# A macaron block on eight cores: three feature groups instead of two alternate between the two tiles, and h has eight slots instead of six

## The chip, the cores and the metric

One Trainium2 chip, all 8 cores, one launch. The metric is device time in microseconds (us) of the slowest core, from the runs of the kernel; the median stands for a kernel. Each core works alone: no core waits for another, and no data goes between them. The engines are named as the profile names them: PE (TensorE matmul), DVE (VectorE), ACT (ScalarE), POOL (GpSimd) and SP (SyncE, which issues all DMAs here).

## What is computed

A macaron block: half a mixture of experts (FFN), attention, half a mixture of experts again, each with a residual and on a normalised input. Cut to what matters:

```python
x = x + 0.5 * ffn(layernorm(x)); x = x + attn(layernorm(x)); x = x + 0.5 * ffn(layernorm(x))

def attn(x):                          # 16 heads of 16, one K and V head for all, causal
    q, k, v = x @ Wq, x @ Wk, x @ Wv
    return softmax(mask(q k^T / 4)) v @ Wo + bo

def ffn(x):                           # 32 experts of 96 features, the same weights in both FFNs
    probs = softmax(x @ gate_weight.T); top 8 of 32, normalised
    # the 4 lower ranks move to the most similar of the 4 upper ones where similarity >= 0.5
    combine = sum(one_hot(rerouted) * weights)
    for e in range(32):
        g, u = split(x @ wgu[e].T)
        y += (silu(g) * u) @ wd[e].T * combine[:, e]
```

The input is 4 batches of 256 rows of 256 columns, in float32.

## The kernel before, in words

A batch of 256 rows is two tiles of 128 rows. Each core owns one tile (OWN) and has the other half of its batch (OTHER) for the keys and values. So the first FFN runs for both tiles, and attention and the second FFN for the own tile alone.

The 32 x 96 features of the FFN are cut into six groups of 512 (g = 0 to 5; 16 features of each expert). A unit is one tile with one group, and the list `UNITS` (line 45) gives their order: units 0 to 11 belong to the first FFN, 12 to 17 to the second. `PAIRED` (line 44) says for how many groups the two tiles alternate; after them come the other groups of the own tile, then those of the other tile. With two paired groups the units are O0, X0, O1, X1, O2, O3, O4, O5, X2, X3, X4, X5 (O own, X other). `LAST_OWN` (line 48) is the unit behind which the own tile's sum is complete.

The weights come in 18 chunks of 512 KB, three for a group: two for the gate and up products, one for the down product. `LOADS` (line 130) is the order of the loads; loads 0 to 6 are the chunks (group, part) (0,0), (0,1), (1,0), (1,1), (0,2), (2,0), (2,1), load 7 is (1,2), 8 and 9 are (3,0) and (3,1), 10 is (2,2), 11 and 12 are (4,0) and (4,1), 13 is (3,2), 14 and 15 are (5,0) and (5,1), 16 and 17 are (4,2) and (5,2). Matmuls of float32 are made of parts: each matrix is split into a high part and a remainder, and a product is three passes. So each chunk needs a step W n on ACT (high part, `w_hi`, line 422 by its helper) and a step WL n (remainder, `w_lo = raw - w_hi`), on DVE (line 650) or POOL (line 383).

Every engine works through a list of steps written out by hand: `PE_STEPS`, `ACT_STEPS`, `DVE_STEPS`, `POOL_STEPS` (lines 71 to 101). An engine takes its list strictly in order, and a step waits on semaphores. The steps of a unit u:

- GU u a (a = 0, 1): six matmuls of 512 columns into one of three PSUM banks. It waits for the split of its chunk, and for the bank, which is free when DVE has done the h of three GU earlier (`hidden_done`, line 810). ACT then does Silu into h and DVE multiplies by the up half (line 664, "h"); units in `TANH_UNITS` (line 124) use Tanh and one more DVE instruction.
- CW u, on POOL (line 294): h times the router's weight of the row. It needs both halves of h and `cw` from the router. The h of unit u lies in slot u % `HR`; GU u 0 of ACT waits for TR u - HR before it writes there (line 456).
- TR u: four transposes of h into the only bank `tr`. It waits for CW u, and for `ht_ready` of u - 1 (line 821), for the bank has to be emptied first: ACT copies it (TR u, `ht_hi`), then DVE subtracts (TR u, `ht_lo`, line 670).
- DN u: twelve matmuls of the transposed h with the down weights, summed over units in the bank `dn`.

The router of the first FFN is R1a to R1f, R2a to R2x and R2c to R2g, mostly small DVE instructions; R2a and R2b are its jobs on PE. LNa, LNe, LNp, LNb are the layernorm; XT transposes its result; QV, KT, QT, SC, PT, PV, AT, OW are attention; XA adds a sum to x. FL n on PE is a number of bf16 matmuls, `FILLS[n]` (line 127), whose result nobody reads. `PADS` and `CONST` on POOL set constants; GW and WQ split the gate and the QKV weights.

Of the kernel before, what the change touches and what calls it, by code (L numbers as in the profile page):

```python
# [85 lines left out]
DVE_STEPS = steps("""
    LNa 0, LNe 0, LNb 0, LNa 1, LNe 1, XT 0, LNb 1, WL 0, XT 1, WL 1, RL 0, R1a 0, R1b 0, WL 2, R1c 0, R1d 0, GU 0 0, GU 0 1,
    R1e 0, R1f 0, WL 3, WL 4, GU 1 0, R2b 0 0, R2x 0 0, GU 1 1, R2b 0 1, GU 2 0, GU 2 1, R2x 0 1, GU 3 0, R2c 0, R2d 0, R2e 0,  # L90
    R2f 0, R2g 0, GU 3 1, WL 8, WL 9, GU 4 0, TR 0, GU 4 1, GU 5 0, WL 11, TR 1, WL 12, TR 2, WL 14, GU 5 1, WL 15, TR 3, GU 6 0,
    GU 6 1, TR 4, GU 7 0, TR 5, GU 7 1, WL 16, GU 8 0, TR 6, GU 8 1, WL 17, GU 9 0, TR 7, GU 9 1, TR 8, XA 0, LNa 2, LNe 2,
    LNb 2, GU 10 0, XT 2, GU 10 1, GU 11 0, QV 0, TR 9, KT 0, SC 0 0, GU 11 1, TR 10, SC 0 1, TR 11, XA 1, LNa 3, SC 0 2, SC 0 3,
    LNe 3, LNb 3, PV 0, XT 3, KT 1, SC 1 0, SC 1 1, SC 1 2, QV 1, PV 1, PT 1 0, SC 1 3, PT 1 1, PT 1 2, PT 1 3, NO 0, NO 1, OW,
    LNa 4, LNb 4, XT 4, RL 1, LNe 4, R1a 1, R1b 1, R1c 1, R1d 1, R1e 1, R1f 1, GU 12 0, GU 12 1, GU 13 0, R2b 1 0, R2x 1 0,
    GU 13 1, R2c 1, R2d 1, GU 14 0, GU 14 1, R2e 1, R2f 1, R2g 1, GU 15 0, GU 15 1, TR 12, GU 16 0, TR 13, GU 16 1, TR 14,
    GU 17 0, GU 17 1, TR 15, TR 16, TR 17, XA 2""")
# [865 lines left out]
```

## Time and profile before

| | us |
|---|---|
| median of 3 runs | 136.81 (136.78 to 136.94) |
| the profiled execution | 137.02 |
| its span, slowest core (core 6) | 135.2 (cores 134.6 to 135.2) |
| PE busy | 122.5 (91%) |
| DVE busy | 81.8 (60%) |
| ACT busy | 68.2 (50%) |
| POOL busy | 53.8 (40%) |

The span goes from the first to the last instruction of a core, in one execution taken with the profiler; the time of that execution holds the start and the end around it too. A busy time is the sum of the engine's instructions. That PE is busy does not say that it does something needed: fills count as busy. The chain of work that ended last is for 76% of the span PE and for 13% DVE. Weights are read at some 300 GB/s until about 37 us, and hardly any DMA runs after that.

### The profile page before, as it was taken

The numbers are of one execution on the slowest core, as the hardware profiler recorded it, in microseconds if no ns is written. First come the engines' busy times: TensorE is split into PE (matmuls) and PEld (weight loads), VectorE is DVE, ScalarE is ACT, GpSimd is POOL, SyncE is SP. The second block draws the span as 40 slices with busy tenths as digits, with TensorE's granted clock in tenths as the row PEclk, the third lists the DMA queues.
The fourth block names the chain that finished last, engine by engine and source line by source line (L and its number), as shares of the span: only waits on it lengthen the run. The fifth ranks groups of instructions, "written<-read, shape, count | busy, mean of one in ns | idle before, by whom it ended". The sixth has DMA issues, their size and how long they took to land.

```text
span 135.2 us, 2439 instructions; the slowest of 8 cores (134.6 to 135.2 us)
## 1 busy us (share of the span) xinstructions
PE 122.5 (91%) x882; PEld 99.2 (73%) x882; DVE 81.8 (60%) x190; ACT 68.2 (50%) x142; POOL 53.8 (40%) x70
## 2 busy tenths in 40 slices
PE   0399888999899999999999899999986999999992
PEld 0238565856799989898898787778735788888991
DVE  0645899899998637636622555386643788333331
ACT  3137795385686186341351997699311832443310
POOL 4331008529994994494130325163101000913300
DMA  5799999999810000000000000000000000000001
GB/s 86 161 336 306 308 343 281 286 379 357 220 66 0 0 5 2 0 0 0 7 0 0 0 0 5 0 0 5 5 0 0 0 2 0 0 7 0 0 0 39
DMA packets 3948, 10.84 MB, mean 80 GB/s; under 512 B 864, under 2 KB 1376, under 8 KB 3936
## 3 DMA queue, kind: packets, MB, share of 16 engines
q1 hardware_dynamic: 3936, 10.69, 26.1%
q8 instruction: 7, 0.11, 0.4%
q14 instruction: 5, 0.04, 0.1%
HBM read 10.55 MB, written 0.13 MB: 79 GB/s over the span
## 4 chain that ended last, share of the span: by engine, by line
PE 76%; DVE 13%; ACT 4%; issue 3%; DMA 2%; POOL 0%; DVEq 0%
PE gu L730 30%; PE dn L730 25%; PE job L730 9%; PE tr L823 6%; DVE w_lo L650 5%; PE job L887 3%; DMA x<-x_in 2%; PE job L770 1%; DVE h L664 1%; ACT L497 1%; ACT L468 1%; DVE cw L646 1%; ACT probs L497 1%; DVE stats L546 1%; PE job L865 1%
## 5 line engine op out<-in xcount | busy, mean ns | idle before, releaser
L294 POOL TENSOR_TENSOR h<-h,cw 128x512 f32<-128x512 f32 x18 | 23.6, 1327 | 33.4 <-DVE h L664 16.6
L730 PE MATMUL gu<-w_hi,xt_hi 128*128 128x512 f32 x72 | 30.2, 420 | 2.4 <-DVE h L664 2.3
L730 PE MATMUL gu<-w_lo,xt_hi 128*128 128x512 f32 x72 | 28.3, 393 | 0.0
L670 DVE TENSOR_TENSOR ht_lo<-tr,ht_hi 128x512 fp32r<-128x512 f32 x18 | 12.4, 690 | 20.0 <-ACT ht_hi L422 20.0
L730 PE MATMUL gu<-w_hi,xt_lo 128*128 128x512 f32 x72 | 22.5, 393 | 0.0
L422 ACT ACTIVATE ht_hi<-tr 128x512 fp32r<-128x512 f32 x18 | 10.8, 599 | 21.1 <-PE tr L823 21.1
L650 DVE TENSOR_TENSOR w_lo<-raw,w_hi 128x1024 fp32r<-128x1024 f32 x13 | 18.7, 1448 | 2.4 <-ACT w_hi L422 2.4
L422 ACT ACTIVATE w_hi<-raw 128x1024 fp32r<-128x1024 f32 x18 | 18.5, 1058 | 0.9 <-DMA raw<-weights 0.9
L730 PE MATMUL dn<-w_hi,ht_hi 128*128 128x256 f32 x72 | 18.8, 296 | 0.0
L730 PEld LDWEIGHTS gu<-w_hi,xt_hi 128*128 128x128 f32 x72 | 13.7, 190 | 5.9 <-DVE w_lo L650 1.9
L730 PE MATMUL dn<-w_lo,ht_hi 128*128 128x256 f32 x72 | 17.7, 278 | 0.0
L383 POOL TENSOR_TENSOR w_lo<-raw,w_hi 128x1024 fp32r<-128x1024 f32 x5 | 13.1, 2632 | 7.4 <-ACT w_hi L422 7.4
L730 PEld LDWEIGHTS gu<-w_hi,xt_lo 128*128 128x128 f32 x72 | 13.5, 188 | 3.1
L730 PEld LDWEIGHTS gu<-w_lo,xt_hi 128*128 128x128 f32 x72 | 13.7, 191 | 2.1
L730 PEld LDWEIGHTS dn<-w_lo,ht_hi 128*128 128x128 f32 x72 | 13.6, 189 | 0.1
L730 PEld LDWEIGHTS dn<-w_hi,ht_hi 128*128 128x128 f32 x72 | 13.5, 188 | 0.2
L730 PE MATMUL dn<-ident_b 128*128 128x512 bf16 x43 | 13.0, 445 | 0.0
L468 ACT ACTIVATE h<-gu 128x256 f32<-128x256 f32 x20 | 7.5, 385 | 7.9 <-PE gu L730 7.8
L730 PE MATMUL dn<-w_hi,ht_lo 128*128 128x256 f32 x72 | 11.4, 280 | 0.0
L823 PE MATMUL tr<-ident,h 128*128 128x128 f32 x72 | 10.9, 274 | 0.3
L468 ACT ACTIVATE h<-gu,rstd 128x256 f32<-128x256 f32 x12 | 5.7, 474 | 8.7 <-PE gu L730 8.7
L823 PEld LDWEIGHTS tr<-ident,h 128*128 128x128 f32 x72 | 8.5, 140 | 2.1 <-issue 0.6
(149 smaller groups left out, 184.8 us busy)
## 6 DMA issues: line engine op xcount, KB each, us to landing
raw<-weights SPq DMA_DIRECT2D x18, 512.0 KB, 14.4
raw_qvk<-qvk_w SPq DMA_DIRECT2D x1, 400.0 KB, 15.1
x<-x_in SPq DMA_DIRECT2D x2, 128.0 KB, 2.7
wo_sb<-wo SPq DMA_DIRECT2D x1, 256.0 KB, 15.7
bo_sb<-bo SPq DMA_DIRECT2D x1, 128.0 KB, 15.7
out_x<-x SPq DMA_DIRECT2D x1, 128.0 KB, 1.7
sim_bd<-sim SPq DMA_DIRECT2D x4, 4.0 KB, 6.6
gate_raw<-gate_t SPq DMA_DIRECT2D x1, 32.0 KB, 6.0
```

What stands on the lines that cost most here:

```text
L294: V.tensor_tensor(mine, mine, cw[:, t, :, None].to_broadcast([P, E, EF]), ALU.mult).then_inc(weighed, 1)
L383: V.tensor_tensor(w_lo[:, c, :], raw[:, c, :], w_hi[:, c, :].bitcast(f32), ALU.subtract)\
L422: return nc.scalar.activation(out_, in_, ACT.Copy, scale=scale)
L468: nc.scalar.activation(mine, gates, ACT.Silu, scale=rstd[:, t:t + 1] if late else 1.0).then_inc(gate_done, 1)
L497: ins = nc.scalar.activation(probs[:, c % 2, a, :], job_bank(step)[:, a * P:(a + 1) * P], ACT.Exp, bias=neg_max[:, t, HB * c + a:HB * c + ...
L546: link(V.bn_stats(stats[:, t, :], x[:, t, :]))
L646: V.tensor_reduce(cw[:, 0:nt, :], prod8.rearrange("p i k e -> p i e k"), AX, ALU.add).then_inc(cw_ready, 1)
L650: V.tensor_tensor(w_lo[:, c, :], raw[:, c, :], w_hi[:, c, :].bitcast(f32), ALU.subtract)\
L670: V.tensor_tensor(ht_lo[:, n % 2, :], tr_bank[:, 0:FC * P], ht_hi[:, n % 2, :].bitcast(f32), ALU.subtract).then_inc(ht_ready, 1)
L730: return nc.tensor.matmul(out_, lhs, rhs, start=start, stop=stop, **kw)
L823: ins = nc.tensor.transpose(tr_bank[:, j * P:(j + 1) * P], h[:, n % HR, j * P:(j + 1) * P], ident[:])
L887: ins = nc.tensor.transpose(dst[:, a * P:(a + 1) * P], probs[:, c % 2, a, :], ident[:])
```

## The change

Three groups are paired instead of two. The units of the first FFN are then O0, X0, O1, X1, O2, X2, O3, O4, O5, X3, X4, X5, and `LAST_OWN` is unit 8 instead of 7. h has eight slots instead of six. The order of the loads stays. All four step lists are written anew, and the numbers of fills too: 48 in place of 49. Tanh is used for one unit instead of two. On PE, GU 4 1 now follows GU 4 0 directly, and fills stand on both sides of GU 5 0 and TR 0. On DVE, WL 9 and WL 11 stand between GU 4 1 and TR 1; WL 16 and WL 17 have gone to POOL. On POOL, WL 7 stands behind CW 2 instead of CW 3, PADS at the head, XA 0 (x + bo) late in attention. The diff, without the parts of the lists that only repeat this:

```diff
-HR = 6
+HR = 8
-PAIRED = 2
+PAIRED = 3
 PE_STEPS
-    XT 0, FL 0, XT 1, GU 0 0, RL 0, GU 0 1, GU 1 0, GU 1 1, R2a 0, GU 2 0, R2b 0 1, R2b 0 0, GU 2 1, GU 3 0, GU 3 1, GU 4 0,
-    FL 1, FL 2, GU 4 1, FL 3, TR 0, GU 5 0, GU 5 1, TR 1, DN 0, GU 6 0, TR 2, DN 1, GU 6 1, DN 2, TR 3, GU 7 0, DN 3, TR 4,
-    GU 7 1, GU 8 0, TR 5, DN 4, DN 5, TR 6, GU 8 1, GU 9 0, TR 7, GU 9 1, DN 6, TR 8, DN 7, GU 10 0, TR 9, GU 10 1, XT 2,
-    GU 11 0, QV 0, KT 0, GU 11 1, QT 1, QT 0, DN 8, DN 9, SC 0 0, TR 10, SC 0 1, DN 10, TR 11, PT 0 0, DN 11, PT 0 1, SC 0 2,
-    SC 0 3, FL 4, PV 0 0, PV 0 1, XT 3, PT 0 2, KT 1, FL 6, PT 0 3, SC 1 0, SC 1 1, SC 1 2, QV 1, FL 7, PV 0 2, PT 1 0, PV 0 3,
-    SC 1 3, PT 1 1, FL 10, PT 1 2, PV 1 0, PV 1 1, PT 1 3, FL 12, PV 1 2, PV 1 3, FL 13, AT 0, AT 1, OW 0, OW 1, FL 16, XT 4,
+    XT 0, FL 0, XT 1, GU 0 0, RL 0, GU 0 1, GU 1 0, R2a 0, GU 1 1, R2b 0 1, R2b 0 0, GU 2 0, GU 2 1, GU 3 0, GU 3 1, GU 4 0,
+    GU 4 1, FL 1, GU 5 0, TR 0, FL 2, FL 3, GU 5 1, TR 1, GU 6 0, DN 0, TR 2, DN 1, GU 6 1, TR 3, DN 2, GU 7 0, TR 4, GU 7 1,
+    DN 3, GU 8 0, TR 5, DN 4, DN 5, TR 6, GU 8 1, GU 9 0, TR 7, DN 6, GU 9 1, TR 8, DN 7, DN 8, GU 10 0, TR 9, GU 10 1, XT 2,
+    GU 11 0, QV 0, KT 0, GU 11 1, QT 1, QT 0, DN 9, SC 0 0, TR 10, SC 0 1, DN 10, TR 11, PT 0 0, DN 11, PT 0 1, SC 0 2, SC 0 3,
+    PV 0 0, FL 4, PV 0 1, XT 3, PT 0 2, KT 1, FL 6, PT 0 3, SC 1 0, SC 1 1, SC 1 2, PV 0 2, FL 7, QV 1, PT 1 0, PV 0 3, SC 1 3,
+    FL 10, PT 1 1, PT 1 2, PV 1 0, PV 1 1, PT 1 3, FL 12, PV 1 2, PV 1 3, FL 13, AT 0, AT 1, OW 0, OW 1, FL 16, XT 4, RL 1,
...
 ACT_STEPS
-    XT 0, GW, W 0, W 1, XT 1, W 2, RL 0, GU 0 0, GU 0 1, W 3, W 4, GU 1 0, GU 1 1, R2a 0, W 5, W 6, GU 2 0, GU 2 1, GU 3 0,
-    GU 3 1, W 7, GU 4 0, W 8, W 9, TR 0, GU 4 1, W 10, GU 5 0, W 11, TR 1, W 12, W 13, GU 5 1, TR 2, W 14, W 15, GU 6 0, GU 6 1,
+    XT 0, W 0, GW, W 1, XT 1, W 2, RL 0, GU 0 0, GU 0 1, W 3, R2a 0, W 4, GU 1 0, GU 1 1, W 5, GU 2 0, W 6, GU 2 1, GU 3 0, W 7,
+    W 8, GU 3 1, W 9, GU 4 0, GU 4 1, GU 5 0, TR 0, W 10, W 11, TR 1, W 12, GU 5 1, TR 2, W 13, W 14, GU 6 0, TR 3, W 15, WQ,
...
 DVE_STEPS
-    LNa 0, LNe 0, LNb 0, LNa 1, LNe 1, XT 0, LNb 1, WL 0, XT 1, WL 1, RL 0, R1a 0, R1b 0, WL 2, R1c 0, R1d 0, GU 0 0, GU 0 1,
-    R1e 0, R1f 0, WL 3, WL 4, GU 1 0, R2b 0 0, R2x 0 0, GU 1 1, R2b 0 1, GU 2 0, GU 2 1, R2x 0 1, GU 3 0, R2c 0, R2d 0, R2e 0,
-    R2f 0, R2g 0, GU 3 1, WL 8, WL 9, GU 4 0, TR 0, GU 4 1, GU 5 0, WL 11, TR 1, WL 12, TR 2, WL 14, GU 5 1, WL 15, TR 3, GU 6 0,
-    GU 6 1, TR 4, GU 7 0, TR 5, GU 7 1, WL 16, GU 8 0, TR 6, GU 8 1, WL 17, GU 9 0, TR 7, GU 9 1, TR 8, XA 0, LNa 2, LNe 2,
+    LNa 0, LNe 0, LNb 0, LNa 1, LNe 1, XT 0, LNb 1, WL 0, XT 1, WL 1, RL 0, R1a 0, R1b 0, R1c 0, R1d 0, R1e 0, WL 2, GU 0 0,
+    GU 0 1, WL 3, R1f 0, WL 4, GU 1 0, GU 1 1, R2b 0 0, GU 2 0, R2x 0 0, GU 2 1, R2b 0 1, R2x 0 1, GU 3 0, R2c 0, R2d 0, R2e 0,
+    R2f 0, R2g 0, GU 3 1, WL 8, GU 4 0, TR 0, GU 4 1, WL 9, WL 11, TR 1, GU 5 0, TR 2, WL 12, GU 5 1, TR 3, GU 6 0, WL 14,
+    GU 6 1, GU 7 0, TR 4, TR 5, GU 7 1, WL 15, GU 8 0, TR 6, GU 8 1, TR 7, GU 9 0, GU 9 1, TR 8, XA 0, LNa 2, LNe 2, LNb 2,
...
-    R2f 1, R2g 1, GU 15 0, GU 15 1, TR 12, GU 16 0, TR 13, GU 16 1, TR 14, GU 17 0, GU 17 1, TR 15, TR 16, TR 17, XA 2
+    GU 13 1, R2d 1, GU 14 0, R2e 1, R2f 1, GU 14 1, R2g 1, GU 15 0, GU 15 1, GU 16 0, TR 12, TR 13, GU 16 1, TR 14, TR 15,
+    GU 17 0, GU 17 1, TR 16, TR 17, XA 2
 POOL_STEPS
-    LNp 0, LNp 1, ATC, GW, CONST, WL 5, WL 6, CW 0, CW 1, CW 2, CW 3, WL 7, PADS, CW 4, CW 5, WL 10, WL 13, CW 6, CW 7, CW 8, WQ,
-    CW 9, XA 0, LNp 2, CW 10, QV 0, CW 11, PT 0 0, PT 0 1, LNp 3, PT 0 2, CS 0, PT 0 3, QV 1, CM 0, CS 1, CM 1, LNp 4, CW 12,
+    LNp 0, LNp 1, PADS, ATC, GW, CONST, WL 5, WL 6, CW 0, CW 1, CW 2, WL 7, CW 3, CW 4, CW 5, WL 10, CW 6, WL 13, CW 7, WL 16,
+    CW 8, WL 17, CW 9, WQ, LNp 2, CW 10, CW 11, QV 0, PT 0 0, PT 0 1, LNp 3, PT 0 2, CS 0, PT 0 3, QV 1, CS 1, XA 0, CM 0, CM 1,
...
-TANH_UNITS = [6, 10]
+TANH_UNITS = [9]
-FILLS = {0: 11, 1: 2, 2: 10, 3: 0, 4: 5, 6: 3, 7: 4, 10: 2, 12: 4, 13: 2, 16: 6, 17: 0}
+FILLS = {0: 11, 1: 8, 2: 1, 3: 3, 4: 3, 6: 3, 7: 4, 10: 1, 12: 4, 13: 2, 16: 8, 17: 0}
```

## Rows read from the trace of the kernel before

**Rows 1.** The page, part 1: busy us, share of the span, instructions.

```profile
PE 122.5 (91%) x882; PEld 99.2 (73%) x882; DVE 81.8 (60%) x190; ACT 68.2 (50%) x142; POOL 53.8 (40%) x70
```

**Rows 2.** Windows: stretch, length; PE, PEld, DVE, ACT, POOL; clock, DMA share, GB/s.

```profile
30.00:35.00 5.00, 4.24 (x21) 3.21 (x20) 5.00 (x6) 2.89 (x5) 5.00 (x4) 1.00 0.98 338
```

**Rows 3.** Chain of work that ended last: start, us, what (29 to 34 us).

```profile
29.47 0.33 DVE h L664
29.80 3.96 DVE w_lo L650 x2
33.76 0.34 DVE h L664
```

**Rows 4.** Timeline of PE, 21 to 41 us: start, us, what, idle before.

```profile
21.53 0.47 PE L730 MATMUL gu<-w_hi,xt_hi 128*128 128x512 f32 x1 [0.58 <-DVE h L664]
...
26.09 0.39 PE L730 MATMUL gu<-w_hi,xt_hi 128*128 128x512 f32 x1
...
27.48 2.76 PE L730 MATMUL dn<-ident_b 128*128 128x512 bf16 x12
29.90 0.58 PE L730 MATMUL gu<-w_hi,xt_hi 128*128 128x512 f32 x1
...
31.47 0.60 PE L823 MATMUL tr<-ident,h 128*128 128x128 f32 x4
...
34.24 0.47 PE L730 MATMUL gu<-w_hi,xt_hi 128*128 128x512 f32 x1 [0.76 <-DVE h L664]
...
40.79 0.40 PE L730 MATMUL gu<-w_hi,xt_hi 128*128 128x512 f32 x1
```

**Rows 5.** Timeline of DVE, 20 to 41 us.

```profile
20.98 0.41 DVE L664 SCALAR_TENSOR_TENSOR h<-h,gu 128x256 f32<-128x256 f32 x1
...
25.66 0.18 DVE L628 TENSOR_REDUCE best<-cand 128x8 f32<-128x32 f32 x1
...
35.28 1.51 DVE L650 TENSOR_TENSOR w_lo<-raw,w_hi 128x1024 fp32r<-128x1024 f32 x1
36.97 0.69 DVE L670 TENSOR_TENSOR ht_lo<-tr,ht_hi 128x512 fp32r<-128x512 f32 x1 [0.19 <-ACT ht_hi L422]
37.91 2.23 DVE L650 TENSOR_TENSOR w_lo<-raw,w_hi 128x1024 fp32r<-128x1024 f32 x1 [0.25 <-ACT w_hi L422]
```

**Rows 6.** Timeline of POOL, 20 to 60 us.

```profile
20.75 4.92 POOL L383 TENSOR_TENSOR w_lo<-raw,w_hi 128x1024 fp32r<-128x1024 f32 x2 [7.37 <-ACT w_hi L422]
...
30.64 2.04 POOL L294 TENSOR_TENSOR h<-h,cw 128x512 f32<-128x512 f32 x1
...
34.65 1.06 POOL L294 TENSOR_TENSOR h<-h,cw 128x512 f32<-128x512 f32 x1
35.66 3.39 POOL L383 TENSOR_TENSOR w_lo<-raw,w_hi 128x1024 fp32r<-128x1024 f32 x1
...
58.20 1.91 POOL L387 TENSOR_TENSOR wqvk_lo<-raw_qvk,wqvk_hi 128x800 fp32r<-128x800 f32 x1
```

**Rows 7.** Timeline of ACT, at 32 us.

```profile
32.11 0.60 ACT L422 ACTIVATE ht_hi<-tr 128x512 fp32r<-128x512 f32 x1 [2.15 <-PE tr L823]
```

**Rows 8.** Timeline of DVE and PE, 83 to 85 us.

```profile
83.49 0.41 DVE L561 TENSOR_SCALAR xn<-x,mv,rstd 128x256 f32<-128x256 f32 x1 [0.74 <-POOL rstd L370]
...
84.20 0.42 PE L770 MATMUL job<-ident,xn 128*128 128x128 f32 x2
```

**Rows 9.** Timeline of PE, 99 to 102 us.

```profile
99.98 1.46 PE L730 MATMUL tr<-ident_b 128*128 128x512 bf16 x6
101.89 0.41 PE L770 MATMUL job<-ident,xn 128*128 128x128 f32 x2 [0.45 <-DVE xn L558]
```

**Rows 10.** Timeline of DVE and PE, 126 to 130 us.

```profile
126.22 0.69 DVE L670 TENSOR_TENSOR ht_lo<-tr,ht_hi 128x512 fp32r<-128x512 f32 x1 [0.66 <-ACT ht_hi L422]
...
129.19 0.63 PE L823 MATMUL tr<-ident,h 128*128 128x128 f32 x4
```

**Rows 11.** Timeline of PE, 5 to 11 us.

```profile
5.89 4.90 PE L730 MATMUL dn<-ident_b 128*128 128x512 bf16 x11
```

More of the change, by code:

```diff
@@ L76 @@
-    SC 0 3, FL 4, PV 0 0, PV 0 1, XT 3, PT 0 2, KT 1, FL 6, PT 0 3, SC 1 0, SC 1 1, SC 1 2, QV 1, FL 7, PV 0 2, PT 1 0, PV 0 3,
-    SC 1 3, PT 1 1, FL 10, PT 1 2, PV 1 0, PV 1 1, PT 1 3, FL 12, PV 1 2, PV 1 3, FL 13, AT 0, AT 1, OW 0, OW 1, FL 16, XT 4,
-    RL 1, GU 12 0, GU 12 1, R2a 1, GU 13 0, R2b 1 0, GU 13 1, FL 17, GU 14 0, GU 14 1, GU 15 0, GU 15 1, GU 16 0, TR 12, GU 16 1,
+    XT 0, FL 0, XT 1, GU 0 0, RL 0, GU 0 1, GU 1 0, R2a 0, GU 1 1, R2b 0 1, R2b 0 0, GU 2 0, GU 2 1, GU 3 0, GU 3 1, GU 4 0,
@@ L79 @@
+    FL 10, PT 1 1, PT 1 2, PV 1 0, PV 1 1, PT 1 3, FL 12, PV 1 2, PV 1 3, FL 13, AT 0, AT 1, OW 0, OW 1, FL 16, XT 4, RL 1,
+    GU 12 0, GU 12 1, R2a 1, GU 13 0, R2b 1 0, GU 13 1, GU 14 0, GU 14 1, FL 17, GU 15 0, GU 15 1, GU 16 0, TR 12, GU 16 1,
     GU 17 0, TR 13, DN 12, GU 17 1, TR 14, DN 13, TR 15, DN 14, TR 16, DN 15, TR 17, DN 16, DN 17""")
 ACT_STEPS = steps("""
-    XT 0, GW, W 0, W 1, XT 1, W 2, RL 0, GU 0 0, GU 0 1, W 3, W 4, GU 1 0, GU 1 1, R2a 0, W 5, W 6, GU 2 0, GU 2 1, GU 3 0,
@@ L82 @@
-    GU 3 1, W 7, GU 4 0, W 8, W 9, TR 0, GU 4 1, W 10, GU 5 0, W 11, TR 1, W 12, W 13, GU 5 1, TR 2, W 14, W 15, GU 6 0, GU 6 1,
-    TR 3, TR 4, GU 7 0, GU 7 1, W 16, WQ, TR 5, W 17, GU 8 0, TR 6, GU 8 1, TR 7, GU 9 0, GU 9 1, TR 8, GU 10 0, GU 10 1, XT 2,
-    GU 11 0, QV 0, GU 11 1, KT 0, TR 9, QT 1, QT 0, TR 10, SC 0 0, TR 11, SC 0 1, PT 0 0, PT 0 1, SC 0 2, SC 0 3, XT 3, KT 1,
-    PT 0 2, PT 0 3, SC 1 0, CM 0, SC 1 1, PT 1 0, SC 1 2, PT 1 1, SC 1 3, CM 1, PT 1 2, PT 1 3, AT 0, AT 1, XT 4, RL 1, GU 12 0,
@@ L86 @@
-    R2a 1, GU 12 1, GU 13 0, GU 13 1, GU 14 0, GU 14 1, GU 15 0, GU 15 1, TR 12, GU 16 0, GU 16 1, GU 17 0, TR 13, GU 17 1,
+    XT 0, W 0, GW, W 1, XT 1, W 2, RL 0, GU 0 0, GU 0 1, W 3, R2a 0, W 4, GU 1 0, GU 1 1, W 5, GU 2 0, W 6, GU 2 1, GU 3 0, W 7,
+    W 8, GU 3 1, W 9, GU 4 0, GU 4 1, GU 5 0, TR 0, W 10, W 11, TR 1, W 12, GU 5 1, TR 2, W 13, W 14, GU 6 0, TR 3, W 15, WQ,
+    W 16, TR 4, GU 6 1, GU 7 0, TR 5, GU 7 1, GU 8 0, TR 6, GU 8 1, W 17, TR 7, GU 9 0, GU 9 1, TR 8, GU 10 0, GU 10 1, TR 9,
@@ L87 @@
+    XT 2, QV 0, GU 11 0, KT 0, QT 1, QT 0, GU 11 1, TR 10, SC 0 0, TR 11, SC 0 1, PT 0 0, PT 0 1, SC 0 2, SC 0 3, XT 3, PT 0 2,
+    KT 1, PT 0 3, SC 1 0, CM 0, SC 1 1, PT 1 0, SC 1 2, PT 1 1, SC 1 3, PT 1 2, PT 1 3, CM 1, AT 0, AT 1, XT 4, RL 1, GU 12 0,
+    GU 12 1, R2a 1, GU 13 0, GU 13 1, GU 14 0, GU 14 1, GU 15 0, GU 15 1, GU 16 0, TR 12, TR 13, GU 16 1, GU 17 0, GU 17 1,
     TR 14, TR 15, TR 16, TR 17""")
 DVE_STEPS = steps("""
-    LNa 0, LNe 0, LNb 0, LNa 1, LNe 1, XT 0, LNb 1, WL 0, XT 1, WL 1, RL 0, R1a 0, R1b 0, WL 2, R1c 0, R1d 0, GU 0 0, GU 0 1,
@@ L90 @@
-    R1e 0, R1f 0, WL 3, WL 4, GU 1 0, R2b 0 0, R2x 0 0, GU 1 1, R2b 0 1, GU 2 0, GU 2 1, R2x 0 1, GU 3 0, R2c 0, R2d 0, R2e 0,
-    R2f 0, R2g 0, GU 3 1, WL 8, WL 9, GU 4 0, TR 0, GU 4 1, GU 5 0, WL 11, TR 1, WL 12, TR 2, WL 14, GU 5 1, WL 15, TR 3, GU 6 0,
-    GU 6 1, TR 4, GU 7 0, TR 5, GU 7 1, WL 16, GU 8 0, TR 6, GU 8 1, WL 17, GU 9 0, TR 7, GU 9 1, TR 8, XA 0, LNa 2, LNe 2,
-    LNb 2, GU 10 0, XT 2, GU 10 1, GU 11 0, QV 0, TR 9, KT 0, SC 0 0, GU 11 1, TR 10, SC 0 1, TR 11, XA 1, LNa 3, SC 0 2, SC 0 3,
@@ L94 @@
[L94 to L97, printed above, removed]
+    LNa 0, LNe 0, LNb 0, LNa 1, LNe 1, XT 0, LNb 1, WL 0, XT 1, WL 1, RL 0, R1a 0, R1b 0, R1c 0, R1d 0, R1e 0, WL 2, GU 0 0,
@@ new lines @@
+    GU 0 1, WL 3, R1f 0, WL 4, GU 1 0, GU 1 1, R2b 0 0, GU 2 0, R2x 0 0, GU 2 1, R2b 0 1, R2x 0 1, GU 3 0, R2c 0, R2d 0, R2e 0,
+    R2f 0, R2g 0, GU 3 1, WL 8, GU 4 0, TR 0, GU 4 1, WL 9, WL 11, TR 1, GU 5 0, TR 2, WL 12, GU 5 1, TR 3, GU 6 0, WL 14,
+    GU 6 1, GU 7 0, TR 4, TR 5, GU 7 1, WL 15, GU 8 0, TR 6, GU 8 1, TR 7, GU 9 0, GU 9 1, TR 8, XA 0, LNa 2, LNe 2, LNb 2,
+    GU 10 0, XT 2, TR 9, QV 0, GU 10 1, GU 11 0, KT 0, SC 0 0, GU 11 1, TR 10, SC 0 1, TR 11, XA 1, LNa 3, SC 0 2, SC 0 3, LNe 3,
@@ L98 @@
+    LNb 3, PV 0, XT 3, KT 1, SC 1 0, SC 1 1, SC 1 2, QV 1, PV 1, PT 1 0, SC 1 3, PT 1 1, PT 1 2, PT 1 3, NO 0, NO 1, OW, LNa 4,
+    LNb 4, XT 4, LNe 4, RL 1, R1a 1, R1b 1, R1c 1, R1d 1, R1e 1, R1f 1, GU 12 0, GU 12 1, R2b 1 0, GU 13 0, R2x 1 0, R2c 1,
+    GU 13 1, R2d 1, GU 14 0, R2e 1, R2f 1, GU 14 1, R2g 1, GU 15 0, GU 15 1, GU 16 0, TR 12, TR 13, GU 16 1, TR 14, TR 15,
+    GU 17 0, GU 17 1, TR 16, TR 17, XA 2""")
 POOL_STEPS = steps("""
-    LNp 0, LNp 1, ATC, GW, CONST, WL 5, WL 6, CW 0, CW 1, CW 2, CW 3, WL 7, PADS, CW 4, CW 5, WL 10, WL 13, CW 6, CW 7, CW 8, WQ,
@@ L100 @@
-    CW 9, XA 0, LNp 2, CW 10, QV 0, CW 11, PT 0 0, PT 0 1, LNp 3, PT 0 2, CS 0, PT 0 3, QV 1, CM 0, CS 1, CM 1, LNp 4, CW 12,
-    CW 13, CW 14, CW 15, CW 16, CW 17""")
+    LNp 0, LNp 1, PADS, ATC, GW, CONST, WL 5, WL 6, CW 0, CW 1, CW 2, WL 7, CW 3, CW 4, CW 5, WL 10, CW 6, WL 13, CW 7, WL 16,
+    CW 8, WL 17, CW 9, WQ, LNp 2, CW 10, CW 11, QV 0, PT 0 0, PT 0 1, LNp 3, PT 0 2, CS 0, PT 0 3, QV 1, CS 1, XA 0, CM 0, CM 1,
+    LNp 4, CW 12, CW 13, CW 14, CW 15, CW 16, CW 17""")
 JOBS = ("XT", "RL", "R2a", "R2b", "QV", "KT", "QT", "SC", "PT", "PV", "AT")
```

## The prediction

> **What bounds the kernel now.** I read the busy line of the page first: TensorE (PE) is busy 122.5 of 135.2 us [rows 1], so the time is PE's work plus the places where PE waits or is handed fills, matmuls whose result nobody reads. So the second view was PE's timeline, read for idle notes and for fill rows. It is solid from about 36 to 74 us. In front of that it is not: 12 fills stand at 27.48 [rows 4], and a wait of 0.76 us at 34.24 that ends with a VectorE (DVE) h. The third view, the chain of waits, says what sets that stretch: from 29.47 to 34.10 it runs over DVE alone, an h, two w_lo splits in 3.96 us, another h [rows 3], and DVE is busy 5.00 of the 5 us from 30 to 35 [rows 2]. The stage from the router to about 36 us is bound by the order of DVE's queue; behind it PE is the bound until attention, where fills cover waits again.
>
> Why did two splits take 3.96 us? That is the row on which the rest hangs. The split of load 11 on DVE started at 35.28 and took 1.51, while GpSimd (POOL) was weighing h until 35.66 [rows 5, 6]: it ended 1.1 us after POOL was done. POOL's own split (load 7) started at 35.66 and took 3.39: it ended 2.3 us after the DVE split was done at 36.79. DVE's next split started at 37.91, took 2.23, and ended 1.1 us after POOL's had ended at 39.05 [rows 5, 6]. Each waits for the other to the end of its instruction, then runs at full speed; and while DVE had its two splits, CW 1 of POOL took 2.04 from 30.64, against 1.06 for the one at 34.65 that came first, so the two engines took turns [rows 3, 6]. An ht_lo, one operand of which lies in PSUM, took its usual 0.69 in the middle of POOL's split [rows 5].
>
> **The change part by part.** Unit 5 is now the other tile's group 2, not the own tile's group 3. So 12 GU jobs, not 10, can run on the first six gate-and-up chunks, and the splits of loads 8 and 9 are wanted one unit later.
>
> *To GU 2 1.* On PE, R2a and both R2b move ahead of GU 2 0; on DVE, R1c to R1e go ahead of WL 2, and WL 3 has to wait for ACT's copy 3, which comes only after two Silu. I put DVE's h of GU 1 0 0.1 later than its 20.98 [rows 5], so GU 2 1 starts at 21.62, not 21.53 [rows 4]; bounds -0.1 and +0.3.
>
> *To GU 5 1.* Five GU follow at 1.39 each (26.09 to 27.48) [rows 4]: 6.95, to 28.6. Their weights are there: POOL's splits of loads 5 and 6 ended at 25.67 [rows 6] and come some 0.2 later, while GU 4 1 would start at 27.2. FL 1 is 8 fills at 0.20 (12 from 27.48 to 29.90) [rows 4]: 1.6, to 30.2. GU 5 0 takes 1.57 (29.90 to 31.47), TR 0 starts at 31.8 and takes 0.36, FL 2 and FL 3 are four fills, 0.8, to 32.95; GU 5 1 ends at 34.5. It waits for h of GU 4 0, which comes 0.33 after the split of load 8, at 32.1: covered by the fills. Before, GU 5 1 started at 34.24 and was done at 35.7 [rows 4]. The same work lies behind PE there: **1.2 us gained** so far. The fills cancel, 12 in each.
>
> *DVE and POOL from 29.5 on.* R2c starts at 25.74 where it started at 25.66 [rows 5], so the router is done at 29.55 (29.47) [rows 3] and POOL's CW 0 starts at 29.70. It holds for 1.0 us, to 30.7; WL 8 on DVE has come by then and runs 1.1 (35.66 to 36.79), to 31.8; CW 1 and CW 2 take 1.0 each (34.65 to 35.66) and end at 33.75 [rows 5, 6]. Now the lists differ: POOL goes straight on to WL 7, before CW 3. DVE meanwhile has h of GU 4 0 (to 32.1), then must do TR 0, whose ht_hi starts on ACT 0.64 behind TR 0's start (31.47 to 32.11) and takes 0.60 [rows 4, 7]: 33.05. ht_lo 0.61, h of GU 4 1 0.33: WL 9 comes at 34.0, 0.25 us behind WL 7. By the rows above it stands until WL 7 is through, 2.4 us (20.75: two in 4.92) [rows 6]: 36.15. WL 9 ends at 37.25; CW 3, which has queued, runs to 38.2; WL 11 to 39.3; only then comes the ht_lo of TR 1, 0.69, at 39.9 [rows 5]. TR 2 on PE needs it, for they share one PSUM bank.
>
> PE, after GU 5 1 (34.5), has TR 1 0.4, GU 6 0 1.4, DN 0 1.4, so it stands before TR 2 at 37.7 and waits to 40.05: **2.3 us, without fills.** TR 2 and DN 1 take 1.9; GU 6 1 starts at 41.9. It started at 40.79 behind the same work [rows 4]: **+1.1 us**. Bounds: if DVE came first, WL 9 would be done at 35.1, WL 7 at 37.5, WL 11 at 38.6, TR 2 at 39.3, GU 6 1 at 41.2: +0.4. The two arrivals move together, since GU 5 0 waits for the h that follows the router on DVE: a later router moves WL 7 and, from 0.15 us on, WL 9 too. So POOL stays first, by 0.1 at least, and I take +1.1.
>
> This is where a rule of the Trainium skill is worth weighing. SBUF — State Buffer, Who interferes with whom, says that a VectorE instruction with two SBUF inputs and a GpSimd instruction that reads SBUF exclude each other for a whole instruction, the first to issue winning, and that they do not share a bandwidth. By that rule the sum is the +1.1 above; the trace agrees (1.51, 3.39 and 2.23 us).
>
> *Behind 42 us.* Loads 16 and 17 go from DVE to POOL, two splits of 2.4. At the same durations POOL has WL 10 done at 46.9, CW 6 (after its h) 49.7, WL 13 52.2, CW 7 (after its h, and DVE's WL 15) 55.5, WL 16 57.9, CW 8 58.9, WL 17 61.3 for DN 8 at 63, CW 9 62.9 and WQ, 1.9 [rows 6], 64.8, ahead of LNp 2, whose variance comes at 65.4. So 0; without these 0.6 us, XT 2 and all of attention would come later by the excess. The own tile's last DN is now DN 8, so XA 0 comes one DN (1.4) later and one DN fewer stands between QT and SC: 0 in sum, as the scores then need qs just when DN 9 ends. One pair of tanh steps less on DVE: off the path. No DMA is moved. Eight h slots: GU 6 waited for TR 0 only in name, done at 32 for a use at 35: 0.
>
> *Attention.* FL 4 goes from 5 fills to 3 and behind PV 0 0, FL 10 from 2 to 1. XT 3 can't start before xn, done at 83.90, plus 0.14: 0.16 ahead of its 84.20 [rows 8]. Behind it PV 0 3 waits for POOL's p_lo, as before, so that some 0.25 of FL 4's two fills comes through at SC 1 3. The fill less at FL 10 does not add to it: PV 1 1 waits for the p_lo of PT 1 1, which comes 0.3 earlier. Bounds 0 and -0.6 (three fills); I take **-0.3**. FL 16 has 8 fills for 6: the idle 0.45 before XT 4 at 101.89 takes the 0.4 [rows 9]: 0, at most +0.1.
>
> *Last stage.* LNe 4 is earlier, while PE has GU work without a gap: 0. DVE does TR 15 before both h of unit 17: 126.22 + 0.61 + 0.86 = 127.7, CW 17 done at 128.85, for TR 17 at 129.19 [rows 10]: 0 with 0.2 to spare.
>
> *The start.* PADS, and ACT's copy 0 before GW, lie under FL 0, whose 11 fills stay (5.89 to 10.79) [rows 11]: 0.
>
> Sum: +1.1 - 0.3 = +0.8. The profiled execution goes from 137.02 to 137.8 (span 135.2 to 136.0); it lies 0.2 above the median of the runs, 136.81, so I forecast 137.6.
>
> **The rivals.** *Half the wait* (0.20). WL 9 gets ahead of WL 7, or WL 11 of CW 3 (TR 2 at 39.1 to 39.3): +0.2 to +0.4 before attention's -0.3, so 136.8. For it: the lead is 0.25 us out of sums over 8 us. Against it: the dependence above.
>
> *The gain stays* (0.12): faster. If WL 9 and WL 11 ran beside WL 7 as if alone (1.1 each from 34.0), TR 1's ht_lo would be done at 36.9, before PE asks at 37.7, and PE would keep the 1.2 us: 136.81 - 1.2 - 0.3 = 135.3. It decides as soon as WL 11 is done before 37.0. Against it: three collisions in the trace, all with a full wait.
>
> *The clock falls* (0.08). The wait of 2.3 us has no fills. The first 11 fills of the run took 0.44 us each, behind an idle PE [rows 11], twice the 0.20 of later: the 1.2 GHz level, for some 4.7 us, read off the fills, as the granted clock is recorded as full. The same again would cost half of that, 2.3: 140.0. Against it: the wait of 0.76 us [rows 4] left the granted clock of its stretch at full [rows 2], though it was shorter.
>
> *A second collision* (0.05), WL 14 behind WL 10 at about 45 us or POOL late for LNp 2: +0.6 more, 138.2.
>
> **How the numbers follow.** Forecast 0.55 (alone 137.3 to 138.0, the bounds of attention), the rivals as given. 0.2% is 0.27 us, about what can be told from no change, so "same" is 136.54 to 137.08. Faster: the kept gain 0.12 and a quarter of the half wait, 0.17. Same: the rest of the half wait, and a little of the forecast, 0.18. Slower 0.65. The range leaves out the kept gain and the fallen clock, 0.20: 136.5 (half wait, attention at its better end) to 138.5 (second collision and its spread).
>
> **What would show it.** GU 5 1 done near 34.5, over 1 us earlier than before; a DVE w_lo of more than 3 us that starts near 34 beside a POOL w_lo of 2.4; TR 2 with idle of about 2.3 before it, put down to DVE ht_lo; GU 6 1 near 41.9; XA 0 at about 64.3. I am wrong if POOL's WL 7 and DVE's WL 9 do not meet, if TR 2 waits under 1 us, or if a step behind 42 us waits that I have at zero.

## The result, and the profile after the change

The kernel after the change takes **139.08 us**, median of 4 runs (138.94 to 139.40), against 136.81 before: ratio 1.0168 [1.0149, 1.0186], or 2.27 us more. The forecast was 137.6 with a range up to 138.5, so the sign was right and the size was not. Ratios, spans and counts of cores below leave out executions in which one die took over 1% longer than the other at a lower clock, or which took over 1.5% longer than the fastest of the same kernel, except where all are named.

The first view to read is the span and mean granted TensorE clock of each core, of the kernel after:

```profile
core 0: 136.1 us, clock 1.000
core 1: 137.6 us, clock 0.988
core 2: 135.3 us, clock 1.000
core 3: 136.0 us, clock 1.000
core 4: 135.2 us, clock 1.000
core 5: 137.1 us, clock 0.988
core 6: 136.5 us, clock 0.988
core 7: 137.1 us, clock 0.988
```

There are two groups, and they don't follow the dies. The cores at full clock took 135.65 us on average, those at 0.988 took 137.08. In the four runs 18 of 32 spans have a clock below 0.995 (so "fallen" in what follows), on other cores each time. Over the four runs the full-clock cores average 135.79 us; before the change the average was 134.75. So the cores that keep their clock lose **1.0 us**, and about half of the cores lose some 1.1 us more (136.93 on average). The time is that of the slowest core, so the second loss is in every run.

Busy time of the whole page, against [rows 1], and PE and its clock in 40 slices; the page is that of core 1, a core of the second group:

```profile
PE 123.0 (89%) x881; PEld 100.4 (73%) x881; DVE 79.5 (58%) x186; ACT 68.2 (50%) x142; POOL 57.9 (42%) x72
PE   0598797999949999999999989999988999999992
PEclk9999999999987999999999999999999999999999
```

PE has hardly more to do than before. Its deepest hole once the work has begun is the 4 in the twelfth slice (38 to 41 us), and that slice and the next, to 45 us, are the only ones whose clock digit is below 9. The profiled execution took 139.4, with a span of 137.6. The chain of waits of core 1 answers to [rows 3]:

```profile
33.77 5.20 DVE w_lo L650 x2
38.97 0.61 DVE ht_lo L670
...
39.71 0.90 PE tr L823 x4
40.62 2.56 PE dn L730 x12
43.18 1.52 PE gu L730 x6
44.69 0.44 PE tr L823 x4
45.13 1.43 PE dn L730 x12
```

Two splits on DVE, 5.2 us, then the ht_lo of TR 1, and only then TR 2. TR 2 takes 0.90 and DN 1 2.56; the next TR and DN take 0.44 and 1.43. PE's timeline on core 1, against [rows 4]:

```profile
34.16 0.60 PE L823 MATMUL tr<-ident,h 128*128 128x128 f32 x4
...
39.71 0.90 PE L823 MATMUL tr<-ident,h 128*128 128x128 f32 x4 [2.16 <-DVE ht_lo L670]
...
42.98 0.57 PE L730 MATMUL gu<-w_hi,xt_hi 128*128 128x512 f32 x1
```

GU 5 1 is done where TR 1 starts, at 34.16, against about 35.7 before; over the eight cores TR 1 starts at 33.75 on average, against 35.12. TR 2 starts at 39.71 behind an idle of 2.16. Core 0 has the same wait at the same place, and its clock stays full:

```profile
39.83 0.63 PE L823 MATMUL tr<-ident,h 128*128 128x128 f32 x4 [2.12 <-DVE ht_lo L670]
41.70 0.40 PE L730 MATMUL gu<-w_hi,xt_hi 128*128 128x512 f32 x1
```

From TR 2 to GU 6 1 it is 1.87 us on core 0 and 3.27 on core 1. To XT 3, in attention, it is 45.08 to 45.09 us from TR 2 on the four cores at full clock and 46.64 to 46.72 on the other four: the fall costs a core 1.6 us. (The spans of the two groups differ by less, as the cores also differ in when they come to TR 2, from 38.67 to 39.83.) The windows from 35 to 45 us of core 1, with the columns of [rows 2]:

```profile
35.00:40.00 5.00, 2.84 (x20) 2.46 (x20) 4.89 (x4) 1.62 (x3) 4.88 (x3) 0.99 0.39 108
40.00:45.00 5.00, 5.00 (x27) 4.67 (x26) 2.15 (x3) 2.76 (x4) 1.48 (x2) 0.67 0.00 0
```

and of core 0:

```profile
35.00:40.00 5.00, 2.88 (x20) 2.50 (x19) 5.00 (x4) 1.76 (x3) 5.00 (x3) 1.00 0.37 84
40.00:45.00 5.00, 5.00 (x39) 4.69 (x38) 2.81 (x6) 4.04 (x6) 1.64 (x2) 1.00 0.00 0
```

Both PEs are busy 2.8 to 2.9 of the 5 us that hold the wait. In the next 5 us core 1 is granted 0.67 and has 27 matmuls where core 0 has 39. Between full and half speed, 0.67 of 5 us is a stretch of 3.3 us at the 1.2 GHz level.

What DVE and POOL did on core 1 answers to [rows 5, 6]. DVE's timeline (the first row is the first of the two splits alone, the second takes both together):

```profile
33.68 3.29 DVE L650 TENSOR_TENSOR w_lo<-raw,w_hi 128x1024 fp32r<-128x1024 f32 x1
33.68 5.29 DVE L650 TENSOR_TENSOR w_lo<-raw,w_hi 128x1024 fp32r<-128x1024 f32 x2
```

POOL's:

```profile
32.46 1.06 POOL L294 TENSOR_TENSOR h<-h,cw 128x512 f32<-128x512 f32 x1
33.48 2.41 POOL L383 TENSOR_TENSOR w_lo<-raw,w_hi 128x1024 fp32r<-128x1024 f32 x1
35.84 4.05 POOL L294 TENSOR_TENSOR h<-h,cw 128x512 f32<-128x512 f32 x2
```

WL 7 on POOL starts at 33.48 and takes its 2.41; WL 9 on DVE arrives 0.20 later and ends at 36.97, 1.08 behind POOL's end; CW 3 and WL 11 then take turns, and the ht_lo is out at 39.6, as the chain has it.

Attention shows on PE of core 0, from XT 3 to AT 0, against [rows 8]:

```profile
84.91 0.41 PE L770 MATMUL job<-ident,xn 128*128 128x128 f32 x2
...
92.87 0.39 PE L730 MATMUL dn<-ident_b 128*128 128x512 bf16 x1
93.09 1.04 PE L887 MATMUL job<-ident,probs 128*128 128x128 f32 x8
...
98.83 0.27 PE L907 MATMUL job<-ident,attn 128*128 128x128 f32 x1
```

Its xn starts at 84.35, so XT 3 follows 0.56 behind it; on the same core before, 0.71 (82.86 and 83.57). From XT 3 to AT 0 it is now 13.92 us; before, 13.75 (83.57 to 97.32). XT 4 on core 1 answers to [rows 9]: eight fills stand where six did, and the idle of 0.45 is gone.

```profile
102.34 1.89 PE L730 MATMUL tr<-ident_b 128*128 128x512 bf16 x8
104.25 0.41 PE L770 MATMUL job<-ident,xn 128*128 128x128 f32 x2
```

From DVE's sum behind the output projection (line 725, at 100.18 before and 102.54 after) to the end of the span it is 35.0 us before and 35.1 after, so the last stage [rows 10] is unchanged.

### The profile page after: what moved, and what is told of

It reads as the page before. It is cut to its first block, busy times and chain, and to the rows that moved or that the text cites. A ratio compares the mean times of both kernels' runs of the same rounds, so it can differ in the third digit from the quotient of the medians.

```text
span 137.6 us, 2432 instructions; the slowest of 8 cores (135.2 to 137.6 us)
## 1 busy us (share of the span) xinstructions
PE 123.0 (89%) x881; PEld 100.4 (73%) x881; DVE 79.5 (58%) x186; ACT 68.2 (50%) x142; POOL 57.9 (42%) x72
## 4 chain that ended last, share of the span: by engine, by line
PE 72%; DVE 10%; ACT 6%; DMA 5%; issue 3%; SPq 1%; POOL 0%; DVEq 0%
PE gu L730 32%; PE dn L730 21%; PE job L730 8%; PE tr L823 6%; DVE w_lo L650 6%; DMA raw<-weights 5%; PE job L887 2%; PE tr L730 2%; ACT w_hi L422 1%; DVE ht_lo L670 1%; ACT L497 1%; ACT L468 1%; ACT ht_hi L422 1%; PE job L770 1%; ACT probs L497 1%
## 5 line engine op out<-in xcount | busy, mean ns | idle before, releaser
L294 POOL TENSOR_TENSOR h<-h,cw 128x512 f32<-128x512 f32 x18 | 22.7, 1275 | 40.2 <-DVE h L664 25.4
L383 POOL TENSOR_TENSOR w_lo<-raw,w_hi 128x1024 fp32r<-128x1024 f32 x7 | 17.0, 2436 | 7.6 <-ACT w_hi L422 7.6
L730 PE MATMUL dn<-w_hi,ht_hi 128*128 128x256 f32 x72 | 19.6, 306 | 0.0
L650 DVE TENSOR_TENSOR w_lo<-raw,w_hi 128x1024 fp32r<-128x1024 f32 x11 | 17.1, 1565 | 2.4 <-ACT w_hi L422 2.4
L730 PE MATMUL dn<-w_lo,ht_hi 128*128 128x256 f32 x72 | 18.4, 286 | 0.0
L730 PEld LDWEIGHTS dn<-w_hi,ht_hi 128*128 128x128 f32 x72 | 14.1, 196 | 0.2
L730 PEld LDWEIGHTS dn<-w_lo,ht_hi 128*128 128x128 f32 x72 | 14.2, 197 | 0.1
L468 ACT ACTIVATE h<-gu 128x256 f32<-128x256 f32 x22 | 8.0, 385 | 11.2 <-PE gu L730 11.2
L730 PE MATMUL dn<-ident_b 128*128 128x512 bf16 x40 | 11.9, 434 | 0.0
L730 PEld LDWEIGHTS dn<-w_hi,ht_lo 128*128 128x128 f32 x72 | 10.1, 196 | 0.0
```

What stands on the lines that cost most here:

```text
L383: V.tensor_tensor(w_lo[:, c, :], raw[:, c, :], w_hi[:, c, :].bitcast(f32), ALU.subtract)\
L468: nc.scalar.activation(mine, gates, ACT.Silu, scale=rstd[:, t:t + 1] if late else 1.0).then_inc(gate_done, 1)
L650: V.tensor_tensor(w_lo[:, c, :], raw[:, c, :], w_hi[:, c, :].bitcast(f32), ALU.subtract)\
```

## The experiments

The first theory to test was: the wait of 2.16 us costs about 1 us (what the change gained earlier is set against it), and the clock that falls behind it costs the other 1.2. The rivals: the loss comes from the order of the units as such, from the eight h slots, or from cores that disturb each other. Ratios below are to the kernel before, at 137.02 us beside e1 to e4 and 137.26 beside e5 to e8. Spans of cores are means over the runs compared; the kernel before stands at 134.75 in the first set and 134.77 in the second, with none of its cores fallen in the executions compared. Over all its 26 executions beside these runs 3 of 208 spans are fallen (clock 0.975 to 0.988, spans of 137.6 to 138.1).

### e1: nine fills in the wait

```diff
-    GU 6 0, DN 0, TR 2, DN 1,
+    GU 6 0, DN 0, FL 20, TR 2, DN 1,
-FILLS = {..., 16: 8, 17: 0}
+FILLS = {..., 16: 8, 17: 0, 20: 9}
-dst = dn_bank if n < FILLS_AFTER_ATTENTION else tr_bank
+dst = job_banks[0] if n == 20 else dn_bank if n < FILLS_AFTER_ATTENTION else tr_bank
...
-if n >= FILLS_AFTER_ATTENTION:
+if n == 20:
+    drained(pe, ("R2a", 0))
+elif n >= FILLS_AFTER_ATTENTION:
```

> The changed kernel with nine fills (0.21 us each, 1.9 us) put before TR 2 on PE, into a PSUM bank that is free there. Theory 1 (TR 2 waits for DVE, and the bare wait lets the clock fall on some cores): TR 2 starts no earlier, near 39.7 us, but every core shows a granted clock of 1.00; the slowest core loses the 1.4 us of the fallen clock, spans of 135.2 to 136.1 on all cores, median about 137.7. Theory 2 (the clock falls for another reason than the bare wait, or on some cores by chance): clocks of 0.988 again on about half of the cores, median about 139.1.

Measured: 138.35 us, ratio 1.0077 [1.0054, 1.0100]; mean span 135.74; none of 72 spans in nine runs is below full clock. PE's timeline on core 4:

```profile
37.45 2.12 PE L730 MATMUL job<-ident_b 128*128 128x512 bf16 x9
39.73 0.63 PE L825 MATMUL tr<-ident,h 128*128 128x128 f32 x4 [0.16 <-DVE ht_lo L670]
```

and its window behind that:

```profile
40.00:45.00 5.00, 5.00 (x39) 4.70 (x38) 2.90 (x5) 4.14 (x6) 1.74 (x2) 1.00 0.00 0
```

TR 2 starts 5.52 us behind TR 1 (34.21), as it does without the fills (34.31 and 39.83 on core 0), so the fills shorten nothing. Full clock is granted on every core, and the mean span is that of the full-clock cores of the kernel after (135.79). The loss in time splits into 1.05 us for the order with its wait (0.0077 of 137; 0.7 to 1.4 by the interval) and some 1.2 for the clock (2.27 less 1.05).

### e7: five fills in the same place

e1, with

```diff
-FILLS = {..., 20: 9}
+FILLS = {..., 20: 5}
```

> The changed kernel with five fills before TR 2 where nine held the clock on all cores: 1.1 us of the wait are bare. Theory 1a (the clock falls by the length of the bare wait, and 1.1 us is too short): all clocks 1.00, median as with nine fills, 0.8% above before. Theory 1b (any bare wait in this place will do): clocks of 0.988 on some cores, median 1.6% above before.

Measured: 138.04 us, ratio 1.0060 [1.0037, 1.0083]; mean span 135.63; none of 48 spans below full clock. PE on core 6:

```profile
40.96 0.63 PE L825 MATMUL tr<-ident,h 128*128 128x128 f32 x4 [1.02 <-DVE ht_lo L670]
```

A bare wait of 1.02 us is left, and the clock holds. The intervals of e1 and e7 overlap, so four fills more or less make no difference that could be told.

### e3: the kernel before, with its own wait laid bare

```diff
-FILLS = {0: 11, 1: 2, 2: 10, 3: 0,
+FILLS = {0: 11, 1: 0, 2: 0, 3: 0,
```

> The kernel before with its twelve fills of FL 1 and FL 2 taken out: PE then has a bare wait of some 2.3 us before TR 0 (about 28.9 to 31.2), where it had fills. No step is later for it. Theory 1 (a bare wait of this size lets the clock fall on some cores): clocks below 1.00 on some cores, windows with a low clock behind 31 us, and about 1.4 us more on those, median about 138.2. Theory 2 (the clock falls for another reason): all clocks 1.00 and the median of before, 136.8.

Measured: 138.57 us, ratio 1.0107 [1.0072, 1.0141]. PE's timeline of core 2, in the one run of the five compared whose cores were all granted full clock:

```profile
30.71 0.63 PE L823 MATMUL tr<-ident,h 128*128 128x128 f32 x4 [1.80 <-POOL h L294]
31.70 0.50 PE L730 MATMUL gu<-w_hi,xt_hi 128*128 128x512 f32 x1 [0.36 <-DVE w_lo L650]
34.12 0.47 PE L730 MATMUL gu<-w_hi,xt_hi 128*128 128x512 f32 x1 [0.77 <-DVE h L664]
```

The spans and clocks of that run and of another of the five, as listed by core:

```
136.94 us: 134.7 134.2 135.2 134.8 134.8 134.6 134.8 134.3   clock 1.000 on all
138.57 us: 134.6 136.8 134.7 134.4 134.8 134.8 134.3 135.8   clock 0.988 on core 1, 0.987 on core 7, 1.000 elsewhere
```

Nothing of the change is in this kernel, and 8 of 40 spans are below full clock (17 of 56 over all seven runs); they average 136.44. The 32 at full clock average 134.69, as the kernel before does. So a bare wait in place of fills costs nothing by itself where the clock holds (the run of 136.94), and about 1.75 us on a core where it falls. The fall belongs to the bare wait and not to the order of the change. The six cores beside the two fallen ones of the second list stand at 134.3 to 134.8, so a core that falls does not hold up the others. The only trace kept of this kernel is of the run at full clock, so behind which of its waits the clock fell is not seen.

### e2: DVE's splits moved behind the copies that PE waits for

```diff
-    GU 4 1, WL 9, WL 11, TR 1, GU 5 0, TR 2, WL 12, GU 5 1, TR 3,
+    GU 4 1, TR 1, GU 5 0, WL 9, TR 2, WL 11, GU 5 1, WL 12, TR 3,
```

> The changed kernel with two splits moved on DVE alone: WL 9 and WL 11 go behind TR 1 and GU 5 0 (WL 9 ahead of TR 2, WL 11 behind it, WL 12 behind GU 5 1). Theory 1 (the splits that stand behind POOL's split hold up TR 1, and that alone makes the change slow): TR 1's ht_lo runs near 35.5 us, TR 2 starts near 37.5 without a wait, GU 6 1 near 39.4, all clocks 1.00, median about 135.4, which is faster than both kernels. Theory 3 (the new unit order costs by itself, as the own tile is done one unit later): the wait goes, but the median stays at or above 136.8.

Measured: 136.25 us, ratio 0.9902 [0.9859, 0.9944]; mean span 133.32; no span below full clock. DVE's timeline on core 4, which runs about 1 us behind the next core (its TR 0 is at 32.42, that of the others at 30.12 to 31.43):

```profile
36.37 0.69 DVE L670 TENSOR_TENSOR ht_lo<-tr,ht_hi 128x512 fp32r<-128x512 f32 x1 [1.67 <-ACT ht_hi L422]
...
37.31 1.60 DVE L650 TENSOR_TENSOR w_lo<-raw,w_hi 128x1024 fp32r<-128x1024 f32 x1
```

and PE's:

```profile
38.34 0.60 PE L823 MATMUL tr<-ident,h 128*128 128x128 f32 x4
```

DVE now idles 1.67 us before the ht_lo of TR 1, which is waiting for ACT and no longer behind a split; WL 9 comes when POOL's WL 7 is through and takes 1.60, not 3.29. TR 2 has no idle note. Nothing was taken from any engine; three splits of one queue changed places, and by the ratio the kernel is 1.3 us faster than before the change [0.8, 1.9]. Against the change as it stood the mean span is 3.1 us less (136.43 over all its cores). So the order of the units isn't what loses; it brings 133.32 against 134.75, **1.4 us, once DVE's queue doesn't give it back**.

### e4: POOL's step only writes

```diff
-V.tensor_tensor(w_lo[:, c, :], raw[:, c, :], w_hi[:, c, :].bitcast(f32), ALU.subtract)...
+if n == 7:
+    link(V.memset(w_lo[:, c, :].bitcast(f32), 0.0))
+    V.memset(w_lo[:, c, :].bitcast(f32), 0.0).then_inc(w_by_pool, 1)
+else:
+    V.tensor_tensor(w_lo[:, c, :], raw[:, c, :], w_hi[:, c, :].bitcast(f32), ALU.subtract)...
```

> The changed kernel in which POOL's split of load 7 is left out: two memsets of its target, which read no SBUF, stand in its place (about 2 us of POOL for 2.4), so the remainder part of group 1's down weights is zero. Theory 1 (the two engines exclude each other while both read SBUF): DVE's WL 9 and WL 11 start near 33.7 us and take 1.2 and at most 1.7, TR 2 starts near 37.5 without a wait, clocks 1.00, median about 135.4. The rival (DVE's two splits are late for another reason, such as ACT's copies or the loads, or POOL's being busy as such): they take 5.3 us again, median about 139.

Measured: 135.71 us, ratio 0.9888 [0.9847, 0.9929]; mean span 133.22; no span below full clock. POOL's timeline on core 5:

```profile
33.55 0.95 POOL L384 MEMSET w_lo<- 128x1024 f32 x1
34.56 0.95 POOL L385 MEMSET w_lo<- 128x1024 f32 x1
35.48 1.57 POOL L294 TENSOR_TENSOR h<-h,cw 128x512 f32<-128x512 f32 x1
```

DVE's:

```profile
33.78 2.35 DVE L654 TENSOR_TENSOR w_lo<-raw,w_hi 128x1024 fp32r<-128x1024 f32 x2
36.05 0.68 DVE L674 TENSOR_TENSOR ht_lo<-tr,ht_hi 128x512 fp32r<-128x512 f32 x1
```

DVE keeps the changed kernel's order, and POOL is there first and occupied from 33.55 to 35.5, 1.96 us in place of the 2.41 that WL 7 takes. But DVE's two splits go through side by side with the memsets, 2.35 us for both in place of 5.29, and the wait before TR 2 is gone. As soon as POOL reads again (the weighing at 35.48) it is POOL that is held, 1.57 in place of 1.06. What makes DVE stand is that POOL's instruction *reads*, not that POOL is busy or came first. The Trainium skill says the same (SBUF — State Buffer, Who interferes with whom): a VectorE instruction with two SBUF inputs contends with a GpSimd instruction that reads SBUF, and not with one that only writes it.

### e5: the fill behind PT 1 1

e2, and in addition:

```diff
-    FL 10, PT 1 1, PT 1 2,
+    PT 1 1, FL 10, PT 1 2,
```

> The kernel of the two moved splits, with FL 10 (one fill) put back behind PT 1 1. In the changed kernel PT 1 1 came 0.15 us later within attention than in the one before, and PV 1 1 behind it waited for its p_lo. Theory: the fill ahead of PT 1 1 is what ate the 0.15 us that XT 3 and PT 1 0 had gained; with it behind, PT 1 3 comes some 0.15 to 0.25 us earlier behind XT 3, and the median is 0.15 to 0.25 below the two moved splits alone (135.2 beside a before of 136.9). Rival: ACT's exponentials bound the chain, and PT 1 3 stays where it is; the same median.

Measured: 135.28 us, ratio 0.9853 [0.9820, 0.9886]; mean span 133.01, which is 0.31 less than e2 (the intervals of the two ratios overlap); 0.18 of it shows in the stretch below. PE on core 0:

```profile
82.49 0.41 PE L770 MATMUL job<-ident,xn 128*128 128x128 f32 x2
...
90.44 0.66 PE L887 MATMUL job<-ident,probs 128*128 128x128 f32 x4
90.94 0.38 PE L730 MATMUL dn<-ident_b 128*128 128x512 bf16 x1
...
96.23 0.27 PE L907 MATMUL job<-ident,attn 128*128 128x128 f32 x1
```

From XT 3, PT 1 1 comes after 7.95 us and AT 0 after 13.74. In e2 and in the changed kernel these were some 8.2 and 13.92 (84.91, 93.09 and 98.83 in the changed kernel); before the change 7.96 (83.57 to 91.53) and 13.75. One fill ahead of PT 1 1 held up the probabilities that the rest of attention waits for.

### e6: six h slots

e2, with

```diff
-HR = 8
+HR = 6
```

> The kernel of the two moved splits with six slots of h in place of eight. GU 6 0 then waits for TR 0 (done at about 32, needed at about 35), GU 8 0 for TR 2. Theory: the two further slots do nothing, the same time as with eight, about 1.0% below before. Rival: the slots are what lets GU run ahead: slower by more than 0.3 us than with eight.

Measured: 136.00 us, ratio 0.9911 [0.9884, 0.9937]; mean span 133.48, against 133.32 with eight. The eight slots bring nothing that could be told from no change.

### e8: two fills less at FL 3

e5, with

```diff
-FILLS = {..., 2: 1, 3: 3,
+FILLS = {..., 2: 1, 3: 1,
```

> The two moved splits, FL 10 behind PT 1 1, and FL 3 with one fill in place of three: GU 5 1 has the h of GU 4 0 at about 31.9 us, while the four fills kept it until 32.6. Theory: PE goes on 0.4 us earlier and meets no new wait, since TR 1, CW 1 and TR 1's ht_lo are all there by then: 0.4 below FL 10 behind PT 1 1 alone, about 134.8 beside a before of 136.9. Rival: the next wait takes it up (TR 2 for ht_lo of TR 1, DVE's WL 9 behind POOL's split), and the median stays.

Measured: 135.25 us, ratio 0.9851 [0.9828, 0.9874]. The mean span fell to 132.70, 0.31 below e5, close to the 0.4 of two fills. The time did not follow: the slowest of the eight cores stayed at 133.2 to 133.5 in its runs (133.5 in e5's profiled one). For the mean core the fills were on the path; whether they are worth anything in the time stays open.

## Why the prediction was right in sign and wrong in size

**The gain up to GU 5 1: right.** 1.2 us was worked out, with GU 5 1 done at 34.5; on core 1 it was done at 34.16, and over the cores the gain was 1.3 to 1.4. e2 shows it kept: 1.4 us of mean span.

**The meeting of WL 7 and WL 9: right, in mechanism and size.** DVE was to come 0.25 us behind POOL and did so by 0.20; WL 9 was to last from 34.0 to 37.25 and lasted from 33.68 to 36.97. The ht_lo of TR 1 was to be out at 39.9 and was out at 39.6, TR 2 to wait 2.3 us and it waited 2.16. GU 6 1 was given at 41.9 and came at 41.70 on core 0. e4 shows the cause, reading against reading, and e2 that DVE's order was all it needed.

**The clock: this step failed.** The sum has no term for the clock behind the bare wait; the fall stood among the rivals, at 0.08, and outside the range. The argument against it was the wait of 0.76 us that had left the clock at full [rows 4], which is a third of the wait that was forecast. It happened on 18 of 32 spans, in every one of the four runs, and e1 puts 1.2 of the 2.27 us down to it. Nor did the prediction ask on how many cores: a fall on any one of eight is enough to set the time. Its price was too high: the 2.3 us, half of the 4.7 read off the first fills [rows 11], came to 1.6 by the stretch from TR 2 to XT 3. The row that spoke for this rival was in the prediction, the fills at 0.44; it was weighed too lightly. With the 1.0 of the cores at full clock and the 1.2, the sum would have been 139.0.

**Attention, -0.3: wrong, it was 0.** XT 3 did come earlier behind its xn, by 0.15 (0.56 against 0.71), as the row of xn had it [rows 8]. But the prediction says of the fill at FL 10 only that one less "does not add to it". In the new list that fill stands ahead of PT 1 1, where it stood behind it; from XT 3 to AT 0 it became 0.17 longer, and e5 gives that back (13.74). The count of the fills was read from the diff, their place was not.

**The costs put at nothing held up** where they can be seen: the slots (e6), FL 16 (the idle before XT 4 took the two fills), the last stage (35.0 and 35.1 us). On the full-clock cores the sum is +1.0 where +0.8 was forecast. Against the means before, they start GU 6 1 1.0 us later (41.24 against 40.21), XT 3 0.8 and AT 0 1.0: the wait's +1.1 stands, nearly, and the attention's -0.3 does not. That WL 16 and WL 17 on POOL are free was not tried by itself, but the trace bears it out: on core 0 POOL is through with WQ behind them at 65.14 and then idles 0.32 us for LNp 2 (65.45), which could not have come earlier, and XA 0 stands at 64.08, where 64.3 was worked out.

**The best version** found is e5 (e8 is level with it): 135.28, ratio 0.9853 to the kernel before. It is the time that "the gain stays" was given, 135.3, by coincidence: the splits didn't run side by side, they were put where nobody waits behind them, and attention's -0.3 is not in it.

## What to carry to other kernels

Look at what is queued *behind* an instruction that may have to stand: here a split that nobody needed yet stood 2.2 us for another engine's reads, and the one copy for which PE waited was behind it; moving such splits a few places back turned a loss of 2.3 us into a gain. Where TensorE is the bound, price a bare wait twice, by its own length and by the clock behind it, and take the chance of the second over all cores, since one is enough. A list that is redone has to be read for where each filler stands, not only for how many there are.
